# A third result bank, earlier own features, a gate on raw rows, and six chunks a layer by SyncE's row fetches

## What was changed

The chunks that SyncE fetches become six a layer, at other places, and a register load takes 32 row numbers instead of 8. A block's result has three banks and a chunk's sum three instead of four. A block's turning and own features come 16 chunks earlier; the bias is added by two products in a split of two float32r parts instead of one float32 product. The weight steps of block 18 lie within the chunk loop. The gate multiplies the rows before normalisation: `logit = ((x @ gate_w) - mean * sum(gate_w)) * inv_std + gate_b`; each block's transpose and gate follow its addition, and normalising the rows moves behind the scores. The third batch has five blocks and the last three. A ScalarE instruction that brings the table of exponentials stands behind the square root of the last batch. The experts' split weights are separate tensors, and the fetched rows lie in the place of one of them.

```diff
-SUMS = 4
+SUMS = 3
-SINGLE = (62, 122, 182, 242, 302)
+SINGLE = (54, 106, 158, 210, 262, 309)
-INDICES = 8
+INDICES = 32
-BATCHES = ((0, 6), (6, 12), (12, 16), (16, 20))
+BATCHES = ((0, 6), (6, 12), (12, 17), (17, 20))
 def turn_after(b):
-    return min(b * PER_BLOCK + 8, CHUNKS - 5)
+    return max(2, b * PER_BLOCK - 8)
 def self_after(b):
-    return min(b * PER_BLOCK + 12, CHUNKS - 2)
+    return max(6, b * PER_BLOCK - 4)
 def w_steps_after(b, u):
-    first, slots = closes(b) + 2, STEPS_OF if b < NK - 2 else 8
+    first, slots = (closes(b) + 2, STEPS_OF) if b < NK - 2 else (closes(b) + 1, CHUNKS - closes(NK - 2) - 1)
+def added_after(b):
+    return finish_after(b) + 2
+NORM_STEPS, CHOICE_STEPS = 6, 13
 def routing_chunk(j, step):
...
+    return batch_at(j) + (1, 1, 2, 4, 4, 5, 6, 6, 7, 9, 9, 10, 11, 12, 12, 15, 16, 16, 17)[step]
+def normalised_after(k):
+    j = next(j for j in EARLY_BATCHES if k < BATCHES[j][1])
+    return batch_at(j) + 13 + k - BATCHES[j][0]
-        block_sum = [bank[2 + i][:, 0:D] for i in range(2)]
+        block_sum = [bank[i][:, 0:D] for i in (2, 3, 7)]
...
-                sp.dma_start(single_src[:, i * P:(i + 1) * P], io["src"][c * P:(c + 1) * P].rearrange("(a e) -> a e", a=1))\
+                sp.dma_start(single_src[0:P:INDICES, i, :], io["src"][c * P:(c + 1) * P].rearrange("(a e) -> a e", e=INDICES))\
                   .then_inc(single_src_in, 16)
...
-                    sp.load(registers, single_src[0:1, i * P + p0:i * P + p0 + INDICES])
+                    sp.load(registers, single_src[p0:p0 + 1, i, :])
...
+                    pool.wait_ge(normed, k + 1)
                     pool.indirect_dma_start(
                         disp, bass.IndirectOffsetOnAxis(ap=slot_to[0:rows_of(k), k:k + 1], axis=0),
...
             def route(j, nth=0):
+                for k in range(*BATCHES[j]):
+                    if nth or k >= NK - 2:
+                        take_x(k, nth)
                 square_root(j, nth)
-                for k in range(*BATCHES[j]):
-                    take_normed(k, nth)
+                nc.scalar.activation(other_table[:, :], ones[0:1, 0:1], ACT.Exp)
                 exponentials(j, nth)
...
             def self_step(S, l, b, nth=0):
-                if nth or b >= 2:
-                    pe.wait_ge(S["evicted"], nth * NK + b - 1)
+                if nth or b >= len(block_sum):
+                    pe.wait_ge(S["evicted"], nth * NK + b + 1 - len(block_sum))
...
-                nc.tensor.matmul(block_sum[b % 2], ones[0:1, 0:P], gnn_bias[:, l, :], start=False, stop=False)\
+                nc.tensor.matmul(block_sum[b % len(block_sum)], ones_r[:, :], gnn_hi[:, l, :], start=False, stop=False)
+                nc.tensor.matmul(block_sum[b % len(block_sum)], ones_r[:, :], gnn_lo[:, l, :], start=False, stop=False)\
                     .then_inc(S["self_done"], 1)
...
+            def turn_x(k, nth=0):
+                pe.wait_ge(L[1]["evicted"], nth * NK + k + 1)
...
+                    last = nc.tensor.transpose(turned_bank[1][:, h, :], x_rows[:, k, h * 128:(h + 1) * 128], ident[:, :])
...
-                        for w in w_steps_after(b, c):
+                        for w in w_steps_after(b, c) if b < NK - 1 else ():
                             weight_step(S, l, b, w)
+                    for k in range(NK - 2) if l == 1 else ():
+                        if c == added_after(k) + 1:
+                            turn_x(k)
+                        if c == added_after(k) + 2:
+                            gate(k)
...
+                for w in range(W_STEPS):
+                    weight_step(S, l, NK - 1, w)
...
-                    V.tensor_tensor(lgs[0], gate_bank[:, k0:k1, :], gate_b[:, None, :].to_broadcast(wide), ALU.add)
+                    V.tensor_tensor(lgs[1], gate_sum[:, None, :].to_broadcast(wide), along(mean[1][:, k0:k1]), ALU.mult)
+                    dve.drain()
+                    V.tensor_tensor(lgs[0], gate_bank[:, k0:k1, :], lgs[1], ALU.subtract)
+                elif step == 1:
+                    dve.drain()
+                    V.tensor_tensor(lgs[0], lgs[0], along(inv_std[1][:, k0:k1]), ALU.mult)
+                    dve.drain()
+                    V.tensor_tensor(lgs[0], lgs[0], gate_b[:, None, :].to_broadcast(wide), ALU.add)
...
+            def route_all(j, nth=0):
+                k0, k1 = BATCHES[j]
+                for step in range(NORM_STEPS + CHOICE_STEPS):
+                    route(j, step, nth)
+                    if step == NORM_STEPS + 2:
+                        normalise(1, k0).then_inc(normed, 1)
+                    if step == NORM_STEPS + 8:
+                        for k in range(k0 + 1, k1):
+                            normalise(1, k).then_inc(normed, 1)
```

More of the change, by code:

```diff
@@ L100, in finish_after, with turned_until @@
     return closes(b) + PER_BLOCK
+def added_after(b):
+    return finish_after(b) + 2
 def batch_at(j):
-    return finish_after(BATCHES[j][1] - 1) + 2
-def gated_at(j):
-    return batch_at(j) + 9 + BATCHES[j][1] - BATCHES[j][0]
+    return added_after(BATCHES[j][1] - 1)
 EARLY_BATCHES = range(len(BATCHES) - 1)
 LATE_BATCH = len(BATCHES) - 1
-assert all(gated_at(j) + 14 < CHUNKS for j in EARLY_BATCHES)
+assert all(batch_at(j) + 18 < CHUNKS for j in EARLY_BATCHES)
 assert all(finish_after(b) < opens(b + HELD) for b in range(NK - HELD))
+NORM_STEPS, CHOICE_STEPS = 6, 13
 def routing_chunk(j, step):
[L119 to L126, removed]
+    return batch_at(j) + (1, 1, 2, 4, 4, 5, 6, 6, 7, 9, 9, 10, 11, 12, 12, 15, 16, 16, 17)[step]
+def turned_until(chunk):
+    return (sum(turn_after(b) <= chunk for b in range(NK)), sum(added_after(k) < chunk for k in range(NK - 2)))
+def normalised_after(k):
+    j = next(j for j in EARLY_BATCHES if k < BATCHES[j][1])
+    return batch_at(j) + 13 + k - BATCHES[j][0]
 def build(nc, io, out):
@@ L168, in build @@
         gnn_bias = sb("gnn_bias", [1, 2, D])
+        gnn_hi, gnn_lo = sb("gnn_hi", [1, 2, D], R32), sb("gnn_lo", [1, 2, D], R32)
+        ones_r = sb("ones_r", [1, P], R32)
         stats = sb("stats", [P, NK, 6])
@@ L182, in build @@
         carry = sb("carry", [P, 2, EXPERTS])
+        gate_sum = sb("gate_sum", [P, EXPERTS])
+        other_table = sb("other_table", [1, 1])
         turned_rows = sb("turned_rows", [128, 2, H, P])
[L184 to L187, removed]
+        turned_x = sb("turned_x", [128, 2, H, P])
         slot_info = [sb(f"slot_info{v}", [SLOT_TILE, SLOT_TILES, 2], U32) for v in range(2)]
         w_raw = sb("w_raw", [128, FT * D * 2])
-        w_hi, w_lo = sb("w_hi", [128, FT * D * 2], R32), sb("w_lo", [128, FT * D * 2], R32)
+        w1_parts = [sb(f"w1_{part}", [128, FT * D], R32) for part in ("hi", "lo")]
+        with nc.sbuf_tensor("until_experts", [128, FT * D], F32) as until_experts:
+            pass
+        w2_parts = [sb(f"w2_{part}", [128, FT * D], R32) for part in ("hi", "lo")]
+        single = until_experts[:, 0:2 * D].rearrange("p (i d) -> p i d", i=2)
+        pass_sums = until_experts[0:WIN, 2 * D:3 * D]
+        at = 3 * D
+        single_src = until_experts[:, at:at + len(SINGLE) * INDICES].bitcast(I32)\
+            .rearrange("p (i n) -> p i n", n=INDICES)
         def in_turn(stack, name, shape, dt=F32):
@@ L227, in build @@
         mid_lo = sb("mid_lo", [128, FT, SLOTS], R32)
[L229 to L233, removed]
+        first_hi, first_lo = (w[:, :].rearrange("p (h f) -> p h f", h=H) for w in w1_parts)
+        second_hi, second_lo = (w[:, :].rearrange("p (t d) -> p t d", t=FT) for w in w2_parts)
         def held(b):
@@ L248, in build @@
         before_bank = bank[0][:, NK * EXPERTS:NK * EXPERTS + 6 * EXPERTS].rearrange("p (k e) -> p k e", e=EXPERTS)
+        gate_sum_bank = bank[0][:, D - EXPERTS:D]
         edges_in, gate_in, bias_in, gnn_bias_in = sem("edges_in"), sem("gate_in"), sem("bias_in"), sem("gnn_bias_in")
@@ L259, in build @@
         bias_turned, bias_copied = sem("bias_turned"), sem("bias_copied")
+        gnn_bias_hi, gnn_bias_split = sem("gnn_bias_hi"), sem("gnn_bias_split")
         var_ready, std_ready = sem("var_ready"), sem("std_ready")
@@ L281, in build @@
         var2_ready, std2_ready = sem("var2_ready"), sem("std2_ready")
-        normed, normed_turned, normed_in, gate_used = sem("normed"), sem("normed_turned"), sem("normed_in"), sem("gate_used")
+        normed, x_turned, x_taken, gate_used = sem("normed"), sem("x_turned"), sem("x_taken"), sem("gate_used")
+        gate_summed = sem("gate_summed")
         scores_ready, exps_ready = sem("scores_ready"), sem("exps_ready")
@@ L511, in _ @@
                         pool.wait_ge(slots_ready, 2 * len(BATCHES))
+                        pool.wait_ge(normed, 2 * NK)
             pool.wait_ge(disp_empty, 2 * EXPERTS * 16)
@@ L581, in _ @@
             nc.scalar.activation(bias_cols[:, :], bank[3][:, 0:BIASES], ACT.Copy).then_inc(bias_copied, 1)
+            act.wait_ge(gnn_bias_in, 2 * 16)
```

(129 more changed lines are left out.)

14 lines of the change are left out of this document (7 added, 7 removed).

## The computation

```python
def rgcn_layer(x, W, self_w, b):
    msg = einsum('ni,rio->rno', x, W)[edge_type, src]
    return segment_sum(msg, dst) + x @ self_w + b
h = relu(rgcn_layer(layernorm(x), W1, self_w1, b1))
x = x + rgcn_layer(h, W2, self_w2, b2)
t = layernorm(x)
probs = softmax(t @ gate_w + gate_b)
expert = argmax(probs); prb = max(probs)
pos = running count of tokens of the same expert          # kept if pos < 391
y = (relu(t @ w1[expert] + b1) @ w2[expert] + b2) * prb * kept
return x + nan_to_num(y)
```

## Where the time went without the edit

| what | us |
|---|---|
| median of 3 runs (lowest, highest) | 1050.5 (1049.52, 1051.67) |
| profiled execution, its own time | 1051.07 |
| its span | 1049.3 |
| first gather of layer one, last, first of layer two, last | 31.7, 417.1, 437.8, 824.4 |
| last transfer of the late batch's scatter lands, first expert's rows in | 869.9, 874.8 |
| PE busy, POOL busy, DVE busy, ACT busy | 893.8, 652.2, 587.7, 219.6 |
| granted TensorE clock, mean, as a share of full speed | 0.937 |

### One profiled run, no edit

One profiled execution on the slowest core, in us unless ns is written; L12 is line 12 of the kernel. 1 busy time (PEld: TensorE's weight loads), 2 busy tenths in 40 slices (PEclk: granted clock), 3 DMA queues, 4 the chain that ended last, 5 costly groups with the idle time before them and its releaser, 6 DMA issues.

```text
span 1049.3 us, 20350 instructions
## 1 busy us (share of the span) xinstructions
PE 893.8 (85%) x5192; PEld 770.5 (73%) x5192; DVE 587.7 (56%) x1733; ACT 219.6 (21%) x321; POOL 652.2 (62%) x695
## 2 busy tenths in 40 slices
PE   1597997998897999788899997989999946999992
PEld 1476786887776877676786786878777745999992
DVE  6744454454543644244475665455656423789994
ACT  4001111111111212101111121012112013566561
POOL 3677777777777777277777777777777720031223
PEclk9989899898998999869899999999999966999996
DMA  8334635435436444133434435434444412645630
GB/s 263 119 108 119 188 113 154 153 112 144 117 113 223 119 115 145 37 107 113 143 109 118 144 113 148 113 113 112 117 114 116 155 40 76 199 138 167 187 93 19
DMA packets 73909, 133.66 MB, mean 127 GB/s; under 512 B 18280, under 2 KB 49034, under 8 KB 73785
## 3 DMA queue, kind: packets, MB, share of 16 engines
q0 software_dynamic: 32784, 85.78, 28.5%
q1 hardware_dynamic: 35022, 40.89, 12.5%
q10 hardware_dynamic: 5979, 5.60, 1.6%
HBM read 113.09 MB, written 22.48 MB: 129 GB/s over the span
## 4 chain that ended last, share of the span: by engine, by line
PE 47%; POOL 21%; DMA 15%; issue 13%; DVE 3%; DVEq 1%; ACT 0%; SPq 0%; POOLq 0%; ACTq 0%
POOL ring L483 20%; PE bank L780 14%; DMA ring<-table,src_rows 13%; PE bank L810 12%; PE bank L935 5%; PE bank L936 4%; PE bank L937 4%; PE bank L798 2%; PE bank L800 2%; DMA rows<-in_x 1%; DVE accum L1142 1%; PE bank L829 1%; PE bank L959 1%; PE bank L944 1%; PE bank L821 1%
## 5 line engine op out<-in xcount | busy, mean ns | idle before, releaser
L483 POOL DMA_INDIRECT ring<-table,src_rows x616 | 586.6, 952 | 215.3 <-issue 197.9
L780 PEld LDWEIGHTS bank<-hot,ring 128*128 128x128 f32 x2464 | 365.2, 203 | 168.1 <-DMA ring<-table,src_rows 124.9
L780 PE MATMUL bank<-hot,ring 128*128 128x112 f32 x2464 | 406.7, 294 | 82.2 <-DMA ring<-table,src_rows 68.0
L1142 DVE TENSOR_TENSOR accum<-bank,accum 128x224 f32 x626 | 245.1, 392 | 367.0 <-PE bank L780 334.8
L810 PE MATMUL bank<-weights,accum 128*128 128x256 f32 x1280 | 378.3, 394 | 0.1
L810 PEld LDWEIGHTS bank<-weights,accum 128*128 128x128 f32 x1280 | 209.6, 197 | 7.4 <-DVE accum L1142 0.3
L1138 DVE TENSOR_SCALAR hot<-key_iota,key 128x112 f32<-128x112 f32 x626 | 181.8, 293 | 0.1
L530 POOL DMA_INDIRECT out<-y_out,slot_info x32 | 36.0, 1125 | 136.7 <-DVE y_out L1339 129.7
L606 ACT ACTIVATE accum<-empty_rows 128x2048 f32<-128x2048 f32 x37 | 70.8, 1914 | 188.4 <-PE bank L810 180.1
L588 ACT ACTIVATE turned_rows<-bank 128x256 f32<-128x256 f32 x40 | 15.4, 384 | 221.3 <-PE bank L789 204.5
L593 ACT ACTIVATE rows<-bank 128x256 f32<-128x256 f32 x20 | 7.7, 385 | 246.6 <-PE bank L810 246.6
(11 more groups left out here) (162 smaller groups left out, 627.6 us busy)
## 6 DMA issues: line engine op xcount, KB each, us to landing
single<-table SPq DMA_DIRECT2D x1280, 1.0 KB
w_raw<-in_L_ffn_w SPq DMA_DIRECT2D x16, 1024.0 KB, 6.2
ring<-table,src_rows POOLq DMA_INDIRECT x616, 2.8
dispatched<-empty_rows SPq DMA_DIRECT2D x16, 393.5 KB
weights<-in_L_gnn_W SPq DMA_DIRECT2D x4, 1024.0 KB, 7.5
slot_rows<-dispatched SPq DMA_DIRECT2D x8, 392.0 KB
slot_res<-dispatched SPq DMA_DIRECT2D x8, 392.0 KB
table<-rows ACTq DMA_DIRECT2D x19, 128.0 KB
```

The source lines that it names most:

```text
L483: pool.indirect_dma_start(ring[:, q, :], None, table[l], bass.IndirectOffsetOnAxis(ap=src_rows[:, c:c + 1], axis=0),).then_inc(L[l]["slot" ...
L780: last = nc.tensor.matmul(chunk_sum[c % SUMS][:, h, :], rows_in[:, h * 128:(h + 1) * 128], hot[:, c % HOTS, :], start=True, stop=True)
L1142: return V.tensor_tensor(at, chunk_sum[u % SUMS].rearrange("c h (r n) -> c h r n", r=R), at, ALU.add)
```

## Timing with the edit

New time over old: 1.0101, so slower.

The changed kernel takes 1061.63 us (median of four runs, 1060.12 to 1062.50) against 1051.09 us for the kernel before: a ratio of 1.0101, 95% interval 1.0083 to 1.0118. It is about 10 us slower. The profiled execution took 1060.12 us, its span is 1058.4 us.

The account below looks back on a forecast made before the run. Within a layer GpSimd's gathers, 1.25 us a chunk, were taken to pace the work. Gains of 4 + 4 + 7 = 15 us off 1050.5 gave 1036 us, range 1029 to 1055.

Parts of the forecast that it names:

- just in time: SyncE's fetches, first layer: the sixth ends near 416 us, while chunk 309 is due near 417.
- the load of 32 row numbers: SyncE's register load in a fetch: 1.3 us for 32 numbers, against 0.79 for eight; saves about 7 us a fetch.
- 44 us off six fetches: SyncE's fetches, first layer: longer loads save about 7 us a fetch, six of them 44 us.
- a sixth fetch at the old speed: SyncE, first layer: five fetches end at 392.4 us, each near 68 us; a sixth would end near 460 us.
- The other side of the forecast: At 0.054 us a number, sixth fetch ends near 432 us, second layer loses its gain: 1058 us; slower 0.21.
- The layer ends: TensorE's work after each layer's last chunk: 4 us gained at each end, the saved gather included.
- the 24 weight steps: TensorE at both layer ends: 48 records, 10.5 us after the last chunk; the change leaves about 18 steps.
- The chain behind the second layer: Last weight step to scores and first scatter: gating raw rows removes four normalise, transpose, copy and gate rounds, about 6 us.
- The scatter that left the late batch: Late batch after the second layer: one scatter fewer gains another 1.3 us.
- The three sum banks: TensorE's chunk sums: three banks instead of four should cost little, since TensorE can lag inside the 20-slot ring.

## Review

### Why the prediction was wrong

**The main cause.** SyncE could not issue six fetches within the first layer: it needed 67.0 us from the start of one to the start of the next, and the gathers between two of the fetched chunks take 64 us, ahead of the last one 58 us. In the changed kernel the sixth ended at 435.5 us, TensorE had been idle for it for 13.5 us, and the second layer began 17.8 us later than before (455.6 against 437.8 us). That outweighs all gains, which come to 8.7 us, and leaves 9.1 us in the profiled spans. With the list of five fetched chunks put back and all the rest of the change kept, the kernel took 1040.5 us instead of 1061.6; with the new fetches alone in the kernel before, 1073.4 us against 1049.9; with six fetches of half as many transfers, each writing two rows, 1038.6 us.

**The step that failed.** The forecast said that SyncE would be just in time, the last fetch ending near 416 us; it ended 19.5 us later. The term that was mis-sized is the load of 32 row numbers, put at 1.3 us, measured at 2.13 us. That figure was a straight line through a load of one number on ScalarE (0.63 us) and a load of eight on SyncE (0.79 us). The two points belong to different engines, and ScalarE's is high: the same load of one number took 0.31 to 0.32 us at its fastest on three other engines in the trace of before. The source view of that load (count, duration in ns min/median/max):

```profile
L302 DVEq TENSOR_LOAD <-passes_i x2: 310/310/311, 424.0 to 863.0; - x2
...
L302 ACTq TENSOR_LOAD <-passes_i x2: 572/626/681, 435.0 to 856.8; - x2
```

SyncE's own two points, 0.79 us for eight and 2.13 us for 32, give 0.056 us for each number. The forecast took 44 us off six fetches for the longer loads. The changed kernel run with loads of eight numbers had its sixth fetch end at 465.5 us, so the loads of 32 took 30.0 us off. That is 14 us of the 19.5. The other 5.5 us lie in the time from which the 44 us were taken off: it put a sixth fetch at the old speed at 460 us, one fetch of 68 us behind the fifth, and left out the gap between two fetches (in the kernel before 71.6 us from start to start).

The Trainium skill bears on this: "Runtime: NRT & Kernel Launch", section "Instruction fetch mechanics", says that a register load costs about 200 ns for each register even in bulk. The trace agrees that the cost goes by the number, but not with the figure: SyncE's loads, which read SBUF here, cost 0.056 us a number.

**The other side of the forecast happened.** The prediction named it: at 0.054 us a number the sixth fetch would end near 432 us, the first layer's end would move 14 us, and the kernel would take 1058 us; slower had a chance of 0.21. Measured were 435.5 us, 17.8 us and 1061.6 us. Its range stopped at 1055 us, ahead of its own second case: the two cases lie more than 20 us apart, and the range was drawn around one.

**Why the second layer was not late.** Its six fetches start with the gathers (1.4 us behind them), where in the first layer they start 8 us behind them (39.6 against 31.7 us), and they share SyncE's queue with fewer other transfers: the last four, with none between them, took 249.8 us together, 63.0 us from start to start, against 67.0 in the first layer and 64 us of gathers. The last fetch was issued by 840.1 us and TensorE took the chunk at 843.8 us without a wait. When the changed kernel ran with loads of eight numbers (1116.6 us) the last four took 272.5 us, 68.4 us from start to start, and the second layer was late too. No run moved the other transfers out of the first layer.

**The layer ends, put at 4 us each.** At the first layer's end that was nearly right: with fetches in time the second layer began 3.0 us earlier with five chunks and 3.8 us earlier with six of half as many transfers. At the second layer's end it was wrong: 0.3 and 2.2 us. Six of the 24 weight steps did leave the end, as forecast (36 records behind the last sum, before 48), but in the second layer that shortened the time from the start of the last sum to the last weight step only from 11.1 to 10.3 us, where in the first it fell to 8.4 us. TensorE was idle for 1.3 us ahead of the last 32 records, until VectorE had added the last sum, and VectorE was still at the third batch's routing (till 833.2 us in the kernel with five chunks; in the kernel before those steps were done by 824.2 us, ahead of its load of window offsets). Nor did the last sum come earlier with five chunks: 396.3 us after the layer's first gather, before 395.8; with six of half as many transfers 394.4. This is read from traces; no run took the routing away.

**The chain behind the second layer, put at 6 us,** was right: from the last weight step to the first late scatter 12.7 us instead of 18.4, in the changed kernel and in both faster variants. The scatter that left the late batch, put at 1.3 us, gave 0.4 us in the changed kernel and 1.0 us with five chunks.

**The three sum banks cost little,** as forecast: TensorE's sums waited 5.2 us for VectorE's additions in the kernel with five chunks, before 5.8 us. No run put the fourth bank back alone.

Without the late fetch 9 to 11 of the 15 us forecast were gained: 1040.5 and 1038.6 us were measured against 1049.9 for the kernel before.

### What to carry to other kernels

When work is moved to a helper engine, write down its whole cycle (issue, loads, gaps, what else is on its queue) and compare it with the interval at which its results are due; where the cycle is longer, be it by the 3 us of this case, the lateness adds up at every turn and falls due at the last. Price a batched operation from two sizes on the same engine; two engines' rows do not make a line. And when the forecast has two cases with nothing between them, the range has to hold both, or the chance of the second has to be argued away first.

### What the runs showed of the hardware

A transfer of one row with its address in a register holds SyncE for 0.22 us but comes only every 0.43 us (the four loads of a fetch take 8.5 us, of which three lie within the 60.9 us of its 128 rows). One that writes two rows holds it for 0.24 us and comes at much the same pace: 64 of them took 34.2 us, three loads included.

The first load of a fetch, behind other transfers on the same engine, took up to 5.5 us where the median is 2.13 us, though in one gap of the first layer it took 2.1 us; with eight numbers the longest was 3.5 us. What it waits for the trace does not tell.

After the 13.5 us of waiting for the last fetched chunk, TensorE's granted clock was 0.50, its lower level of 1.2 GHz. The windows view of the kernel after around the wait (window, length, busy time and count of PE, PEld, DVE, ACT and POOL, granted clock, DMA share, GB/s):

```profile
427.00:436.00 9.00, 0.00 (x0) 0.00 (x0) 0.00 (x0) 0.00 (x0) 0.00 (x0) 0.53 0.01 2
436.00:438.50 2.50, 2.01 (x7) 1.83 (x8) 0.39 (x1) 0.00 (x0) 0.00 (x0) 0.50 0.78 234
```

The sum of that chunk took 1.20 us; for fetched chunks of the second layer, which came without a wait, it took 0.59 to 0.61 us. So the wait cost its own length and some slow products behind it. TensorE's timelines show how the 20.9 us come about by which the border lies later than with five chunks. The rows are the sums of chunk 308, the last ahead of the wait, and of the last chunk, first in the kernel with five chunks, then in the kernel after:

```profile
416.28 0.59 PE L805 MATMUL bank<-hot,ring 128*128 128x112 f32 x4
...
422.81 0.59 PE L805 MATMUL bank<-hot,ring 128*128 128x112 f32 x4
```

```profile
421.11 0.59 PE L805 MATMUL bank<-hot,ring 128*128 128x112 f32 x4
...
443.66 0.59 PE L805 MATMUL bank<-hot,ring 128*128 128x112 f32 x4
```

TensorE was 4.8 us behind when it began chunk 308, lost 13.6 us more before it began chunk 309 (436.5 against 418.0 us) and 2.4 us more in the slow products from there to the last sum. The 4.8 us I take to be what the four waits ahead had left.
